# Pieces of attention among the ffn chunks and ffn chunks in attention's last slots, in a four-layer kernel

**Profile.** One profiled execution on the slowest core, in us unless ns is written; L12 is line 12 of the kernel. 1 busy time (PEld: TensorE's weight loads), 2 busy tenths in 40 slices (PEclk: granted clock), 3 DMA queues, 4 the chain that ended last, 5 costly groups with the idle time before them and its releaser, 6 DMA issues.

```text
span 1374.9 us, 22607 instructions
## 1 busy us (share of the span) xinstructions
PE 1233.0 (90%) x8860; PEld 918.3 (67%) x8860; DVE 796.6 (58%) x1311; ACT 667.7 (49%) x1114; POOL 379.6 (28%) x460
## 2 busy tenths in 40 slices
PE   4999989999999899877889999979899889898897
PEld 3888867665665555545668888867667666676574
DVE  7743557755566565745355556466676767665243
ACT  3433346555465456765033343246665655556453
POOL 1000324323211000012244444234432343434242
PEclk9999979999999999889999999979999999999897
DMA  7000000110001000010333223110001000010001
GB/s 276 1 1 0 1 2 3 47 56 2 1 2 35 1 2 1 25 47 24 104 103 99 92 92 95 43 47 3 1 2 39 2 2 33 2 45 2 1 16 46
DMA packets 15260, 48.07 MB, mean 35 GB/s; under 512 B 2859, under 2 KB 6960, under 8 KB 14389
## 3 DMA queue, kind: packets, MB, share of 16 engines
q1 hardware_dynamic: 15156, 46.63, 9.9%
HBM read 44.00 MB, written 2.10 MB: 34 GB/s over the span
## 4 chain that ended last, share of the span: by engine, by line
PE 72%; DVE 12%; ACT 9%; issue 4%; DMA 1%; POOL 0%; SPq 0%; POOLq 0%; DVEq 0%; ACTq 0%
PE bank L622 19%; PE bank L738 13%; PE bank L652 9%; PE bank L876 8%; PE bank L836 6%; PE bank L784 4%; ACT probs L1242 4%; DVE negmax L1611 3%; PE bank L752 3%; PE bank L816 2%; PE bank L847 2%; ACT pv L1250 2%; PE bank L764 1%; PE bank L793 1%; PE bank L855 1%
## 5 line engine op out<-in xcount | busy, mean ns | idle before, releaser
L1611 DVE TENSOR_REDUCE negmax<-bank 128x4 f32<-128x1024 f32 (+1 forms) x256 | 249.5, 1017 | 73.0 <-PE bank L793 57.4
L1242 ACT ACTIVATE probs<-bank 128x1024 f32<-128x1024 f32 (+1 forms) x256 | 216.6, 865 | 51.9 <-PE bank L816 44.2
L1828 POOL TENSOR_SCALAR_AFFINE_SELECT probs<-probs 128x512 f32<-128x512 f32 x192 | 124.5, 658 | 304.1 <-ACT probs L1242 304.1
L1771 POOL TENSOR_TENSOR W_lo<-W_lo_whole,W_hi 128x1536 fp32r<-128x1536 f32 x28 | 98.1, 3502 | 134.5 <-ACT W_hi L1049 134.5
L784 PE MATMUL bank<-kT,qT 64*128 64x256 f32 (+1 forms) x1024 | 109.5, 312 | 23.8 <-DVE negmaxT L1629 6.9
L836 PE MATMUL bank<-probs,V 128*32 128x256 f32 (+1 forms) x2048 | 121.1, 355 | 6.2 <-DVE negmax L1611 2.5
L1250 ACT ACTIVATE pv<-bank 128x256 f32<-128x256 f32 x128 | 49.2, 385 | 157.8 <-PE bank L836 157.5
L816 PE MATMUL bank<-qT,kT 64*128 64x256 f32 (+1 forms) x640 | 115.4, 389 | 5.0 <-DMA qT<-negmaxT 2.0
L784 PEld LDWEIGHTS bank<-kT,qT 64*128 64x128 f32 x1024 | 84.5, 197 | 51.9 <-issue 30.6
L1049 ACT ACTIVATE W_hi<-W_lo_whole 128x1536 fp32r<-128x1536 f32 x28 | 41.7, 1488 | 139.9 <-DVE W_lo_whole L1455 139.9
L622 PE MATMUL bank<-xT_hi,W_hi 128*128 128x512 f32 x224 | 88.9, 397 | 10.3 <-DVE xT_lo L1349 5.7
(11 more groups left out here) (194 smaller groups left out, 2729.5 us busy)
## 6 DMA issues: line engine op xcount, KB each, us to landing
W_lo_whole<-in_w SPq DMA_DIRECT2D x28, 768.0 KB, 4.2
Wqkv_lo_whole<-in_Wqkv SPq DMA_DIRECT2D x6, 768.0 KB, 6.4
Wo_lo_whole<-in_Wo SPq DMA_DIRECT2D x4, 1024.0 KB, 6.6
Wqkv<-in_Wqkv SPq DMA_DIRECT2D x2, 1536.0 KB, 7.6
Wdown_whole<-in_Wd SPq DMA_DIRECT2D x1, 2816.0 KB, 14.1
x<-in_x SPq DMA_DIRECT2D x4, 512.0 KB, 5.4
out<-x SPq DMA_DIRECT2D x8, 256.0 KB, 2.0
V_lo_whole<-in_V SPq DMA_DIRECT2D x1, 1408.0 KB, 6.1
```

Source lines behind the costliest of these rows:

```text
L1242: nc.scalar.activation(A[l].probs[gi % 2][kb][:, :, q0 - kb * A[l].probs1:].rearrange("p (b h) q -> p b h q", b=2), B.tensor(key)[:, :, 0: ...
L1611: v.tensor_reduce(A[l].negmax[u % 2][:, qb, :].rearrange("p (b h) -> p b h", b=2)[:, :, 2 * g:2 * g + 2], B.tensor(key)[:, :, 0:2 * nk].re ...
L1771: gp.tensor_tensor(lo, whole, hi.bitcast(F32), ALU.subtract).then_inc(w_low.sem, 1)
L1828: gp.affine_select(out=blk, in_=blk, compare_op=ALU.is_ge, fill=0.0, base=0, pattern=[[0, 4], [1, P]], channel_multiplier=-1).then_inc(cau ...
```

**Old kernel.**

| what | value |
|---|---|
| time, median of 3 (lowest to highest) | 1371.65 us (1370.09 to 1372.38) |
| the profiled execution | 1376.63 us, its span 1374.9 us |
| PE busy | 1233.0 us, 90% of the span, 8860 matmuls |
| DVE / ACT / POOL busy | 796.6 / 667.7 / 379.6 us |
| granted PE clock, mean | 0.953 of full |
| chain that ended last | PE 72%, DVE 12%, ACT 9%, issue 4% |

**Computes.**

```python
x = L0_attn_hidden_states                     # (4, 256, 512) f32
for l in range(4):
    xn = layernorm(x)
    s = attention_l(xn)                       # 32 heads of 16; layers 0, 2, 3: 8 kv heads, rope, causal
    g = silu(ffn_l(xn))                       # layer 1: 32 kv heads, no mask, no rope
    x = x + s * g

# ffn_0: ternary octonion gate/up/down, hidden 1366:  down(silu(gate) * up)
# ffn_1: int4 grouped weight (q - (z + 1)) * scale, one matmul 512 -> 512, + bias (fp16)
# ffn_2: block-scaled weights, hidden 1792:           w2 @ (silu(w1 x) * (w3 x))
# ffn_3: low rank: P = x U1 (rank 128); H = P V1 + b1; Z = (silu(gate) * up) U2; out = Z V2 + b2
```

**Patch.**

- ffn0 and ffn2: gate uses bank 0 and up bank 1 in every chunk; banks 2 and 3 take the first pieces of the next run's attention (projections, stacks turned, row scores of the first groups) among the last chunks. `first_rows` is gone, and its parts stand in ffn0 and ffn2. The buffers of h for ffn0 and ffn2 go from 5 to 4.
- Layer 1's int4 ffn: unpacked in five parts in slots of units 6 and 7, dequantised in units 8 and 9, its tiles in units 10 to 13.
- The silu of layer 1's tiles, of ffn2's first two chunks and of ffn3's first seven is (tanh(x/2) + 1) * x / 2, with the tanh on ACT and the rest on DVE.
- ffn2's chunks 0, 1 and the gate of 2 stand in slots (14, 3) to (15, 3) of run 0; ffn3's chunks 0 to 6 in slots (14, 1) to (15, 3) of run 1.
- Wo's parts are made in unit 1 of the run instead of among the ffn chunks. Buffers in SBUF are laid out anew for it.

The diff, cut to its core:

```diff
-HBUFS = 5
+HBUFS = {0: 4, 2: 4, 3: 5}
...
-GROUP_SLOTS = {(11, 1): 0, (11, 3): 1, (12, 0): 2, (12, 1): 3}
-TILE1_SLOTS = {(13, 0): 0, (13, 1): 1, (13, 3): 2, (14, 1): 3, (14, 2): 4, (14, 3): 5, (15, 0): 6, (15, 1): 7}
-SPLIT1_SLOTS = {(12, 3): 0, (13, 0): 1, (13, 2): 2, (14, 0): 3, (14, 1): 4, (14, 2): 5, (14, 3): 6, (15, 0): 7}
-GATED1_SLOTS = {(13, 1): (0,), (13, 2): (1,), (14, 0): (2,), (14, 2): (3,), (15, 0): (4, 5)}
-LATE1 = 6
+UNPACK_SLOTS = {(6, 1): 0, (6, 3): 1, (7, 0): 2, (7, 1): 3, (7, 3): 4}
+GROUP_SLOTS = {(8, 0): 0, (8, 1): 1, (9, 1): 2, (9, 3): 3}
+TILE1_SLOTS = {(10, 3): 0, (11, 0): 1, (11, 1): 2, (11, 3): 3, (12, 0): 4, (12, 1): 5, (12, 3): 6, (13, 0): 7}
+SPLIT1_SLOTS = {(10, 2): 0, (10, 3): 1, (11, 0): 2, (11, 2): 3, (11, 3): 4, (12, 0): 5, (12, 2): 6, (12, 3): 7}
+TURN2_SLOTS = {(13, 1): 0, (13, 3): 1, (14, 1): 2, (14, 2): 3}
+WEIGHTS2_SLOTS = {(13, 2): 0, (14, 2): 1, (15, 1): 2}
+PART2_SLOTS = {(14, 3): (0, 0), (15, 0): (0, 1), (15, 1): (1, 0), (15, 2): (1, 1), (15, 3): (2, 0)}
+HIDDEN2_SLOTS = {(15, 0): 0, (15, 2): 1}
+CHUNKS2_EARLY = 2
 LOW3_SLOTS = {(13, 1): 0, (13, 3): 1}
-STATS2_SLOTS = {(13, 3): 0, (14, 3): 1, (15, 1): 2}
-SCALE2_SLOTS = {(14, 1): 0, (15, 0): 1, (15, 2): 2}
+CHUNK3_SLOTS = {(14, 1): 0, (14, 2): 1, (14, 3): 2, (15, 0): 3, (15, 1): 4, (15, 2): 5, (15, 3): 6}
+CHUNKS3_EARLY = 7
+STATS2_SLOTS = {(11, 3): 0, (13, 3): 1, (15, 0): 2}
+SCALE2_SLOTS = {(12, 0): 0, (14, 0): 1, (15, 1): 2}
...
-def values_bank(l, U):
-    return 4 if GQA[l] or U == RUN - 1 else 7
+def values_bank(l, U, g):
+    return 7 if not GQA[l] and g % 2 == 0 and U + 1 + g // 2 < RUN else 4
...
-            def first_rows(l):
-                turn_stacks(l, 0, 0, bank=0, keys=(4, 1))
-                turn_stacks(l, 0, 1)
-                project(l, 2, 0, QKV_BANK)
-                for G in range(GROUPS):
-                    for qb in range(2):
-                        scores_rows(l // 2, G, qb, (ROWS[qb], COLS[1 - qb])[G % 2])
-                project(l, 2, 1, QKV_BANK)
-                turn_stacks(l, 1, 0)
-                turn_max(l, 0)
-                for qb in range(2):
-                    scores_rows(l // 2, GROUPS, qb)
...
-                if r == 0 and (U, g) in TILE1_SLOTS:
-                    tile1(TILE1_SLOTS[U, g])
+                if r == 0 and (U, g) in PART2_SLOTS:
+                    e, which = PART2_SLOTS[U, g]
+                    half_chunk(2, e, which, 0)
                     filled_out = True
                 if r == 1 and (U, g) in LOW3_SLOTS:
                     low_rank_in(LOW3_SLOTS[U, g])
+                    filled_out = True
+                if r == 1 and (U, g) in CHUNK3_SLOTS:
+                    e = CHUNK3_SLOTS[U, g]
+                    gate_up(3, e, QKV_BANK if e < 3 else 0)
                     filled_out = True
                 if G >= 1 and not filled_out:
                     weigh_values(r, G - 1, G)
                 if G >= 2:
                     turn_context(r, G - 2, G)
-                if r == 0 and (U, g) in GROUP_SLOTS:
-                    group_values(GROUP_SLOTS[U, g])
                 if tile_turned(U, g) is not None:
                     transposes(2 * r + 1, (tile_turned(U, g),), banks=(NORM_BANK,))
                 for n in rows_turned(r, U, g):
                     turn_rows(*n, OUT_BANK[n[2]])
                 for n in rows_projected(r, U, g):
-                    project_out(*n, 1 if U % 2 == 1 else OUT_BANK[n[2]])
+                    project_out(*n, 1 if U % 2 == 1 else (4, 5)[n[2]])
                 if g == 2 and U + 1 < RUN:
                     turn_max(*unit(r, U + 1))
+                if r == 0 and (U, g) in GROUP_SLOTS:
+                    group_values(GROUP_SLOTS[U, g])
+                if r == 0 and (U, g) in TILE1_SLOTS:
+                    tile1(TILE1_SLOTS[U, g], (U, g) == (12, 3))
+                    filled_out = True
+                if r == 0 and (U, g) in TURN2_SLOTS:
+                    transposes(2, (TURN2_SLOTS[U, g],), banks=(NORM_BANK if (U, g) == (14, 2) else 1,))
+                if r == 1 and (U, g) in CHUNK3_SLOTS and CHUNK3_SLOTS[U, g] >= LAG[3]:
+                    down(3, CHUNK3_SLOTS[U, g] - LAG[3])
                 if G >= 1 and filled_out:
                     weigh_values(r, G - 1, G)
-                if r == 0 and U == RUN - 1 and g >= 2:
-                    transposes(2, (2 * g - 4, 2 * g - 3), banks=(0, 1))
             def ffn0():
-                for e in range(2 * HC0):
-                    gate_up(0, e, 2 * (e % 2))
+                C = 2 * HC0
+                for e in range(C):
+                    half_chunk(0, e, 0, 0)
+                    if e == C - 1:
+                        turn_queries(0, 0, 0, 2)
+                    half_chunk(0, e, 1, 0)
                     if e == 1:
                         weight_sum(2)
+                    if e == C - 5:
+                        project(0, 0, 0, bank=2)
+                    if e == C - 4:
+                        project(0, 0, 1, bank=3)
+                    if e == C - 3:
+                        project(0, 1, 0, bank=2)
+                    if e == C - 2:
+                        project(0, 1, 1, bank=3)
                     if e >= LAG[0]:
                         down(0, e - LAG[0])
-                first = [(0, 0), (0, 1), (1, 0)]
-                for i, e in enumerate(range(2 * HC0 - LAG[0], 2 * HC0)):
-                    down(0, e)
-                    project(0, *first[i], bank=i)
-                project(0, 1, 1, bank=3)
+                turn_keys(0, 0, 0, 0)
+                turn_queries(0, 0, 1, 2)
+                turn_keys(0, 0, 1, 1)
+                down(0, C - 3)
+                scores_rows(0, 0, 0, (0, 2))
+                scores_rows(0, 0, 1, (2, 2))
+                down(0, C - 2)
+                scores_rows(0, 1, 0, (0, 2))
+                scores_rows(0, 1, 1, (2, 2))
+                down(0, C - 1)
+                scores_rows(0, 2, 0, (0, 2))
+                scores_rows(0, 2, 1, (2, 2))
+                project(0, 2, 0, bank=4)
+                scores_rows(0, 3, 0, (0, 2))
+                scores_rows(0, 3, 1, (2, 2))
+                project(0, 2, 1, bank=5)
+                turn_max(0, 0, 6)
+                turn_stacks(0, 1, 0)
+                scores_rows(0, GROUPS, 0, (4, 2))
+                scores_rows(0, GROUPS, 1, (0, 2))
             def ffn2():
                 last = RUN * GROUPS - 1
-                for e in range(2 * HC2):
-                    gate_up(2, e, 2 * (e % 2))
-                    if e == 0:
-                        weigh_values(0, last, last)
-                        turn_context(0, last - 1, last)
+                C = 2 * HC2
+                half_chunk(2, CHUNKS2_EARLY, 1, 0)
+                weigh_values(0, last, last)
+                turn_context(0, last - 1, last)
+                turn_context(0, last, last, 2)
+                down(2, 0)
+                turn_rows(1, SEQS - 1, 0, 3)
+                turn_rows(1, SEQS - 1, 1, 2)
+                down(2, 1)
+                project_out(1, SEQS - 1, 0, 3)
+                project_out(1, SEQS - 1, 1, 2)
+                for e in range(CHUNKS2_EARLY + 1, C):
+                    half_chunk(2, e, 0, 0)
+                    if e == C - 10:
+                        project(2, 0, 0, bank=2)
+                    if e == C - 9:
+                        project(2, 1, 0, bank=2)
+                    if e == C - 5:
+                        turn_keys(2, 0, 0, 2)
+                        turn_keys(2, 0, 1, 3)
+                    if C - 4 <= e < C - 1:
+                        scores_rows(1, (3 * (e - C + 4)) // 2, (3 * (e - C + 4)) % 2, (2, 2))
+                    if e == C - 1:
+                        turn_max(2, 0, 3)
+                    half_chunk(2, e, 1, 0)
+                    if e == C - 10:
+                        project(2, 0, 1, bank=3)
+                    if e == C - 9:
+                        project(2, 1, 1, bank=3)
+                    if C - 4 <= e < C - 1:
+                        scores_rows(1, (3 * (e - C + 4) + 1) // 2, (3 * (e - C + 4) + 1) % 2, (2, 2))
+                    if e == C - 1:
+                        project(2, 2, 1, bank=2)
+                    down(2, e - 1)
+                    if e == CHUNKS2_EARLY + 1:
                         transposes(2, (4, 5), banks=(2, 3))
-                    if e == 1:
-                        turn_context(0, last, last)
-                        for tau in range(2):
-                            turn_rows(1, SEQS - 1, tau, 6 + tau)
-                    if e == 2:
-                        for tau in range(2):
-                            project_out(1, SEQS - 1, tau, 6 + tau)
-                        down(2, 0)
-                    if e == 5:
-                        transposes(2, (6, 7), banks=(0, 1))
-                    if e == 3:
-                        down(2, 1)
-                    if e >= 3:
-                        down(2, e - 1)
-                project(2, 0, 0, bank=0)
```

(159 more changed lines are left out.)

469 lines of the change are left out of this document (265 added, 204 removed).

**Predicted.** The prediction took the kernel as bound by TensorE nearly everywhere (90% busy), with losses left where stages meet. Gains of 8, 23, 8 and 5 us, 44 together, gave 1371.65 - 44 = 1328 us, 8 times in 10 between 1300 and 1354.

**Outcome.** Faster: a run takes 2.8% less time than it did.

The kernel after takes 1332.22 us (median of 4, 1331.91 to 1332.78) beside 1370.87 us before: a ratio of 0.9724, with a 95% interval from 0.9698 to 0.9751. The profiled execution's span is 1330.7 us, before 1374.9.

What follows compares the result with a forecast made beforehand.

Steps and rivals of the forecast that it cites:

- 91 us are lost where stages meet, and about half comes back.: Where ffn and attention meet, TensorE waits and runs at a lowered clock: 91 of 300 us lost, 44 forecast to return.
- four stretches: 150 to 200, 550 to 725, 900 to 950 and 1275 to 1300 us, losing 18.3, 46.1, 17.3 and 9.3 us.
- TensorE's work almost as it is: Whole kernel: the change leaves the amount of TensorE's work nearly unchanged; no size given.
- 8, 23, 8 and 5 us: Time forecast to come back at 150 to 200, 550 to 725, 900 to 950 and 1275 to 1300 us; 44 together.
- Fills these four places with each other's work.: Where stages meet: row scores and projections wait on vector maxima and copies while gate, up and down run beside them; 44 us.
- the third place: 900 to 950 us, between ffn2 and run 1: 17.3 us lost before, 8 us forecast to come back.
- where 5 were forecast: 1275 to 1300 us, about the end of run 1: 9.3 us lost before, 5 us forecast to come back.
- The table loads among exponentials: End of the first run: 16 silu table loads, 20.6 us, leave ScalarE where TensorE waits for exponentials; no separate gain given.
- the second place: 550 to 725 us, end of run 0 and head of ffn2: 46.1 us lost before, 23 us forecast to come back.
- Weight chunks of ffn2 still wait for buffers that attention frees late.: At ffn2: a reason given why less than the full 71 us comes back; no size of its own.
- The int4 work only moves.: Layer 1's int4 ffn: its work only moves into slots filled to 93%, a reason against the full 71 us; no own size.
- The way to the other side: First and third ffn: 50 chunks each stall TensorE about a microsecond, 50 us against 44, ending near 1378 us; slower: 0.08.

Runs made afterwards that it cites:

- run 0: Not a follow-up run: the attention of layers 0 and 1 inside each kernel; first to last exponential 444.7 us before, 451.7 after.
- run 1: Not a follow-up run: the attention of layers 2 and 3 inside each kernel; first to last exponential 363.4 us before, 370.2 after.

**Why the prediction was right in its time, and where its steps were off.**

The main cause of the gain of 38 us is not one thing, and its largest single part is a function: with tanh in place of silu, the eight tiles of layer 1's ffn no longer make ScalarE change its function table among the exponentials of attention. With silu put back for these tiles, and nothing else changed, attention of layers 0 and 1 (run 0) grew by 12.7 us in the trace and the kernel from 1353.6 to 1368.8 us.

The change was taken apart step by step, from the kernel after back to the kernel before. The ratios are to the kernel before, timed on the same chip; a part's worth by them is good to 4 to 6 us and holds in this order. The last column is TensorE's idle time in each trace (span less the page's busy time), which has no clock in it. ffn0, ffn2 and ffn3 are the ffn stages of layers 0, 2 and 3; run 0 is the attention of layers 0 and 1, run 1 that of layers 2 and 3. A run has 16 units of four slots, and a slot handles one group of heads.

| part of the change, undone on top of those above it | ratio then | worth, us | TensorE idle then, us |
|---|---|---|---|
| (the kernel after) | 0.9724 | | 114.2 |
| ffn chunks in the last slots of both runs, layer 2's first pieces among ffn2's chunks | 0.9819 | 13.0 | 121.1 |
| ffn2's weight chunks and turned tiles ready before ffn2 begins | 0.9866 | 6.4 | 129.0 |
| tanh instead of silu for layer 1's eight tiles | 0.9982 | 15.9 | 138.8 |
| layer 0's first pieces among ffn0's chunks | 1.0025 | 5.9 | 143.6 |
| the rest: int4 work spread over units 6 to 13, one bank each, Wo's parts in slots | 1 | -3.4 | 141.9 |

The 5.9 and the -3.4 us are not clear of nothing. The tanh alone, in the kernel before, gave 8.6 us: run 0 became 16.8 us shorter in the trace and ffn2 behind it 6.7 us longer, as it now waited for its turned tiles (5.7 and then 9.7 us). With the eight tiles in units 10 to 13 instead of 13 to 15 nothing was given back (ffn2 took 294.3 us with silu and 293.9 with tanh). So the tanh is worth 9 to 16 us, by what stands around it.

- **91 us are lost where stages meet, and about half comes back.** The prediction took four stretches, 300 us in all, where an ffn meets a run of attention, counted 44 us back and 1328 us for the kernel; 1332.2 were measured. Counted its way, by idle time and by busy time at a lowered clock, the places lost 91.0 us before and 34.3 after, so 57 came back there, not 44. The other term, "TensorE's work almost as it is", erred too: the same 8860 matmuls count as 1192 us at full speed after and 1175 before. Some 7 of these 17 us come from the way of counting (a matmul at the lower clock level takes less than twice its time, see the last section), about 10 are real, and why the same matmuls are busy longer stays open. The last 5.5 us between the 44.2 us of the traces and the 38.7 of the medians are a slow profiled execution of the kernel before. That the sum hit the time was luck in part: its errors went against each other.
- **Place by place.** Forecast were 8, 23, 8 and 5 us; 10.5, 25.0, 13.8 and 7.4 us of loss went away. Each forecast is too small, the third by most.
- **"Fills these four places with each other's work."** This is the step that was mis-sized most. The three moves that fill the places of layers 2 and 3 are worth 13 us together. Layer 0's first pieces among ffn0's chunks are worth 5.9 by the ratios and brought run 0's first exponential 7.7 us forward in the traces. At the third place, between ffn2 and run 1, the interleaving moved the loss: from 725 to 860 us, where the kernel before lost nothing, the kernel after lost 7.9 us, and with the pieces put back behind ffn2 run 1's first exponential came at 894.1 us, as with them among the chunks (893.9). For the last slots of run 1 the mechanism was wrong: with ffn3's seven chunks put back into ffn3 the kernel took 1332.0 us, as with them in the slots; they made the slots 11.3 us longer for 11.2 us of work and left their 7 us of idle time as it was. The 25 us about the last exponential of run 1 lost 5.4 us idle and 3.9 us by the clock before; with the chunks out of the slots they lose 6.4 us idle at a clock of 1.00, with them 1.9 us. But over the last slots and ffn3 together the idle time is 17.9 us without the chunks in the slots and 16.6 with them, so that filling gave 1.3 us where 5 were forecast.
- **The table loads among exponentials.** The prediction named the 16 loads, 20.6 us of ScalarE, as part of the second place's 23 us and gave them no price. They are the largest single part. TensorE's waits for exponentials went from 7.4 to 16.7 us when the loads were put back among the exponentials of units 10 to 13. The Trainium skill's page "ScalarE: Activation LUTs", section "Table sets: the hidden batching unit", says that exp and tanh lie in one set, so that one follows the other without a load; the trace agrees, with no load between 400 and 620 us where the tiles used tanh, and 16 where they used silu. Its section "What ACT_TABLE_LOAD costs" gives 1283 ns for the load and 1380 ns more for a drain. The trace shows 1283 ns and no drain: an exponential began 0.01 us after a load had ended, and the load 0.06 us after the copy before it. The measurement decides: a load cost ScalarE 1.28 us here.
- **"Weight chunks of ffn2 still wait for buffers that attention frees late."** Wrong, and in the kernel's favour. The loss between 628 and 700 us fell from 20.1 us (72 less 58.37 at 0.89) to 1.4. With the chunks taken out of the slots that head stayed good; with the inputs made ready late again on top of that it lost 16.6 us instead of 6.0 (614 to 700 us), and the kernel 6.4 us.
- **"The int4 work only moves."** Right: what is left of the change without the other parts is within the measurement of nothing. But it makes room: the tiles turned and the weights split in slots (13, 1) to (15, 1) stand where the int4 tiles stood.
- **The way to the other side**, 50 chunks that stall TensorE by a microsecond each with one bank for gate and one for up, did not come: its waits for silu from 30 to 900 us are 6.4 us in 7 waits. The banks alone were not tried.

**What to carry to other kernels.**

A chunk of work placed in a slot fills only the wait at the point of the engine's order where it stands. In the last slots of run 1 the chunks made the slots longer by their own length and left 7 us of idle time; that this time was spread over many short waits is the likely reason, and was not tested. Look for what stands at the start of a stage instead (inputs made ready on slower engines, loads behind a wait that they don't need) and for a function that drags its table in and out among others. And price each part alone: most of the text of this change moved work between stages, and one function in eight tiles gave about as much as all the moves in layers 2 and 3.

**What the runs showed of the hardware.**

The granted clock differs from run to run of one program, and the time with it: of 19 executions the kernel before took 1361.7 us at a mean clock of 0.971 in one and 1374.2 at 0.958 in another, the kernel with silu and late inputs 1354.6 us at 0.979 and 1371.4 at 0.964. The same ffn3, all 22 chunks and the same instructions, in two kernels, with the other two moves undone too and then with only ffn3's chunks put back:

```profile
1261.20:1347.10 85.90, 75.48 (x304) 51.60 (x296) 32.86 (x50) 36.76 (x62) 30.89 (x26) 0.88 0.07 25
```

```profile
1250.40:1330.10 79.70, 68.89 (x296) 48.30 (x292) 32.88 (x50) 36.67 (x62) 30.86 (x26) 0.99 0.07 27
```

6.2 us apart by the clock alone, with 10.4 and 10.8 us idle. ffn3 took 85.9 us at 0.88 in the kernel before too, so some of the 19.3 us by which it is shorter after is this and no work moved. The moves do not decide it: the kernel with silu, late inputs and all moves undone took 84.4 us for its ffn3 at 0.90, and with only layer 0's first pieces moved on top of that, far ahead of ffn3, 79.7 us at 0.99. What does decide it no run here settles.

A matmul at the lower of the clock's two levels (1.2 against 2.4 GHz) does not take twice its time. In the kernel before, matmuls of 384 columns stand in unbroken rows, here two of a row at a granted clock of 0.50 and two of a row at 1.00 (start us, length us; the next begins before one has ended):

```profile
915.16 0.52 PE L738 MATMUL bank<-Wqkv_lo,xT_hi 128*128 128x384 f32 x1
915.48 0.52 PE L738 MATMUL bank<-Wqkv_hi,xT_lo 128*128 128x384 f32 x1
942.41 0.34 PE L738 MATMUL bank<-Wqkv_lo,xT_hi 128*128 128x384 f32 x1
942.59 0.34 PE L738 MATMUL bank<-Wqkv_hi,xT_lo 128*128 128x384 f32 x1
```

They start 0.32 us apart at the lower level and about 0.17 at the higher. Over the whole trace of the kernel before, matmuls that stand wholly at the lower level fill 104 us, and as many of the same tiles and shapes at the higher level 60 us: a factor of 1.73, an estimate from the starts in the trace. With it the 110 us busy at the lower level before and the 48 after count as 63 and 28 us of full-speed work instead of 55 and 24. The work is then 1187 us before and 1196 after, and the four places where stages meet lost 87 us before and 32 after, so that 55 came back there.
